# GpSimd and ScalarE compute a graph layer's score columns, and VectorE adds the attention mask in 12 of 32 banks

## The edit

- The two graph columns: GpSimd multiplies `rows` by w1 and w2 in four instructions of 128x512 a graph, and ScalarE sums each product of 256 with a copy that accumulates, eight a graph. Before, VectorE did both in eight multiply-and-reduce instructions of 128x256.
- `ADDED` has 12 entries instead of 8, so 20 instead of 24 mask matmuls are left for a graph.
- The beginning: the stages run from -3 to 20 instead of -4 to 19; the adjacency of graph 0 is loaded ahead of Wv, and the remaining weights after q and k of the first group are stacked; the two fills of `k_st` and the `spread` columns stand in stage 0 ahead of the first maximum, and `take_fold` after its twentieth.
- All five lists of calls, and `M_ORDER`, are in a new order. The lists of TensorE, and those of GpSimd and ScalarE apart from the new calls, are left out below.

```diff
-FIRST, LAST = -4, 20
+FIRST, LAST = -3, 21
...
         M_ORDER = (
-            ("v", 1, 0), ("av", 0, -3), ("den", 0, -1), ("f2", 0, -2), ("av", 1, -3), ("qk", 0, 1),
-            ("max", 0, 0), ("qk", 1, 1), ("v", 0, 1), ("pT", 0, -2), ("pT", 1, -2), ("den", 1, -1),
-            ("pT", 2, -2), ("pT", 3, -2), ("qk", 2, 1), ("wo", 0, -1), ("wo", 1, -1), ("max", 1, 0),
-            ("qk", 3, 1),
+            ("qk", 3, 0), ("v", 1, 0), ("av", 0, -3), ("den", 0, -1), ("f2", 0, -2), ("av", 1, -3),
+            ("max", 0, 0), ("qk", 0, 1), ("qk", 1, 1), ("v", 0, 1), ("pT", 0, -2), ("den", 1, -1),
+            ("pT", 1, -2), ("pT", 2, -2), ("qk", 2, 1), ("pT", 3, -2), ("max", 1, 0), ("wo", 0, -1),
+            ("wo", 1, -1),
         )
         m_use, m_taken = {}, []
         for s in range(FIRST, LAST):
@@ -171,7 +172,7 @@
                     m_taken.append((name, i, s + off))


-        ADDED = (3, 7, 11, 15, 19, 23, 27, 31,)
+        ADDED = (1, 3, 7, 9, 11, 15, 17, 19, 23, 25, 27, 31,)
...
 # sync (the DMA queue)
+            def load_rest():
+                weight(g_p[:, 3, :], W1, d_wrest)
+                sp.dma_start(wo[:], Wo.rearrange("(c p) o -> p c o", p=P)).then_inc(d_wrest, 16)
+                sp.dma_start(ab_col[:, 0, :], a1).then_inc(d_wrest, 16)
+                sp.dma_start(ab_col[:, 1, :], a2).then_inc(d_wrest, 16)
+                for c in range(FT):
+                    sp.dma_start(ab_col[:, 2, c:c + 1], bv[c * P:(c + 1) * P].rearrange("(p a) -> p a", a=1)).then_inc(d_wrest, 16)
+                sp.dma_start(bo_row, bo.rearrange("(a d) -> a d", a=1)).then_inc(d_wrest, 16)
...
                 if b == 0 and i == 1:
+                    load_rest()
                     load_next(1)
-                if b == 0 and i == 3:
-                    sp.wait_ge(c_zero, 1)
-                    sp.wait_ge(c_bias, 3)
-                    for r, part in ((0, b_high), (1, b_low)):
-                        sp.dma_start(bias_rows[r:r + 1, 0, :].bitcast(F32), part.bitcast(F32)).then_inc(d_rows, 16)

...
+                if b == 0 and g == 1:
+                    sp.wait_ge(c_zero, 1)
+                    sp.wait_ge(c_bias, 3)
+                    for r, part in ((0, b_high), (1, b_low)):
+                        sp.dma_start(bias_rows[r:r + 1, 0, :].bitcast(F32), part.bitcast(F32)).then_inc(d_rows, 16)
...
             weight(g_p[:, 0, :], Wq, d_wqk)
             weight(g_p[:, 1, :], Wk, d_wqk)
             sp.dma_start(bq_col[:], bq).then_inc(d_wqk, 16)
             sp.dma_start(bk_col[:], bk).then_inc(d_wqk, 16)
+            sp.dma_start(adj_in[:], adj[0].rearrange("(t p) m -> p t m", p=P)).then_inc(d_adj, 16)
             weight(g_p[:, 2, :], Wv, d_wv)
-            weight(g_p[:, 3, :], W1, d_wrest)
-            sp.dma_start(wo[:], Wo.rearrange("(c p) o -> p c o", p=P)).then_inc(d_wrest, 16)
-            sp.dma_start(ab_col[:, 0, :], a1).then_inc(d_wrest, 16)
-            sp.dma_start(ab_col[:, 1, :], a2).then_inc(d_wrest, 16)
-            for c in range(FT):
-                sp.dma_start(ab_col[:, 2, c:c + 1], bv[c * P:(c + 1) * P].rearrange("(p a) -> p a", a=1)).then_inc(d_wrest, 16)
-            sp.dma_start(bo_row, bo.rearrange("(a d) -> a d", a=1)).then_inc(d_wrest, 16)
-            sp.dma_start(adj_in[:], adj[0].rearrange("(t p) m -> p t m", p=P)).then_inc(d_adj, 16)

             for s in range(FIRST, LAST):
-                load_xT(s + 4); stack(s + 3, 1); load_rows(s + 1); load_adjT(s + 3); stack_max(s + 2, 1)
-                stack(s + 3, 2); store(s - 1); stack(s + 3, 3); load_adj(s + 4); stack_max(s + 3, 0)
-                stack(s + 4, 0)
+                load_adj(s + 2); load_xT(s + 3); stack_max(s + 1, 0); stack(s + 2, 0); stack(s + 2, 1)
+                load_rows(s); load_adjT(s + 2); stack_max(s + 1, 1); stack(s + 2, 2); stack(s + 2, 3)
+                store(s - 2)
...
 # gpsimd
+            def graph_product(b, t):
+                if not here(b):
+                    return
+                pool.wait_ge(x1_done, b * NT + t + 1)
+                if b == 0:
+                    pool.wait_ge(c_w12, 1)
+                else:
+                    pool.wait_ge(pT_ready, b * NT)
+                pool.tensor_tensor(g_p[:, t, :].rearrange("p (k d) -> p k d", k=2),
+                                   rows[b % 2][:, t:t + 1, :].to_broadcast([P, 2, D]), w12[:],
+                                   ALU.mult).then_inc(prod_done, 1)
...
+                graph_product(s - 3, 0); graph_product(s - 3, 1); add_keys(s - 2, 3, 2); graph_product(s - 3, 2)
+                add_keys(s - 2, 3, 3); graph_product(s - 3, 3); split_xT(s); add_keys(s - 2, 5, 0)
+                add_keys(s - 2, 5, 1); low_max(s - 1, 0); add_keys(s - 2, 5, 2); add_keys(s - 2, 5, 3)
...
 # scalar
+            def graph_column(b, t, k):
+                if not here(b):
+                    return
+                act.wait_ge(prod_done, b * NT + t + 1)
+                if b > 0:
+                    act.wait_ge(f2_ready, b)
+                part = g_p[:, t, k * D:(k + 1) * D]
+                act.activation(part, part, ACT.Copy, accum_out=f_col[:, k, t:t + 1]).then_inc(f_done, 1)
...
+                normalise1(s - 1, 1); graph_column(s - 1, 0, 0); weights(s, 4, 1); graph_column(s - 1, 0, 1)
+                split_xT(s + 2); weights(s, 4, 2); take_v(s + 1, 1); graph_column(s - 1, 1, 0)
+                graph_column(s - 1, 1, 1); weights(s, 4, 3); graph_column(s - 1, 2, 0)
+                graph_column(s - 1, 2, 1); weights(s, 5, 0); weights(s, 5, 1); graph_column(s - 1, 3, 0)
+                graph_column(s - 1, 3, 1); divide(s - 2, 0); weights(s, 5, 2); leaky(s - 1, 0); leaky(s - 1, 1)
+                high_max(s + 1, 0); weights(s, 5, 3); weights(s, 6, 0)
...
 # vector, in mask_graph
+                if b > 2:
+                    dve.wait_ge(gmax_done, (b - 2) * NT)
...
-            def graph_column(b, i, k):
-                if not here(b):
-                    return
-                n = 4 * i + k
-                t = n // 2
-                dve.wait_ge(x1_done, b * NT + t + 1)
-                if n == 0 and b > 0:
-                    dve.wait_ge(f2_ready, b)
-                    dve.wait_ge(pT_ready, b * NT)
-                if b * 2 * NT + n >= 2:
-                    dve.wait_ge(f_done, b * 2 * NT + n - 1)
-                hold(dve, held_dve)
-                dve.tensor_tensor_reduce(g_p[:, 0, (n % 2) * D:(n % 2 + 1) * D], rows[b % 2][:, t, :],
-                                         w12[:, n % 2, :], 1.0, 0.0, ALU.mult, ALU.add,
-                                         f_col[:, n % 2, t:t + 1]).then_inc(f_done, 1)
...
-            def take_fold():
+            def clear_rows():
                 dve.memset(k_st[0][3 * HD:KR, :, :].bitcast(F32), -1.0)
                 dve.memset(k_st[1][3 * HD:KR, :, :].bitcast(F32), -1.0)
+                dve.wait_ge(d_wrest, 112)
+                dve.wait_ge(c_pool, 1)
+                for k in range(3):
+                    for c in range(FT):
+                        n = FT * k + c
+                        dve.tensor_scalar(spread[:, n * P:(n + 1) * P], ones[:], ab_col[:, k, c:c + 1], None,
+                                          ALU.mult).then_inc(c_spread, 1)
+            def take_fold():
                 dve.wait_ge(c_fold, 1)
-                dve.tensor_copy(w12[:], o_bank[0][:].rearrange("p (k d) -> p k d", k=2))
+                dve.tensor_copy(w12[:], o_bank[0][:].rearrange("p (k d) -> p k d", k=2)).then_inc(c_w12, 1)
...
+                maximum(s - 1, 31); normalise(s - 2, 1); add_mask(s - 1, 2, 1); moments2(s - 4, 0)
+                if s == 0:
+                    clear_rows()
+                low_part(s, 2); maximum(s, 0); maximum(s, 1); moments2(s - 4, 1); add_mask(s - 1, 2, 3)
+                maximum(s, 2); residual(s - 2, 0); maximum(s, 3); moments1(s - 2, 0); maximum(s, 4)
+                residual(s - 2, 1); moments1(s - 2, 1); maximum(s, 5); add_mask(s - 1, 3, 3); maximum(s, 6)
+                low_part(s, 3); maximum(s, 7); maximum(s, 8); add_mask(s - 1, 4, 1); maximum(s, 9); mask_keys(s)
+                maximum(s, 10); graph_invert(s - 3); maximum(s, 11); add_mask(s - 1, 4, 3); maximum(s, 12)
+                maximum(s, 13); maximum(s, 14); turn_sums(s - 1, 0); maximum(s, 15); maximum(s, 16)
+                add_mask(s - 1, 5, 3); maximum(s, 17); graph_maximum(s - 2, 0); invert(s - 1, 0)
+                graph_maximum(s - 2, 1); maximum(s, 18); add_mask(s - 1, 6, 1); maximum(s, 19)
+                turn_back(s - 1, 0); graph_maximum(s - 2, 2); normalise(s - 1, 0)
+                if s == 0:
                     take_fold()
-                maximum(s + 1, 0); moments1(s - 1, 0); add_mask(s, 2, 3)
+                maximum(s, 20); graph_maximum(s - 2, 3); add_mask(s - 1, 6, 3); maximum(s, 21)
+                mask_graph(s + 1); elu_low(s - 3, 0); maximum(s, 22); low_part(s + 1, 0); maximum(s, 23)
```

(110 more changed lines are left out.)

## The program it belongs to

```python
# layer 1, per graph: H=8 heads, HD=32
q, k, v = x@Wq + bq, x@Wk + bk, x@Wv + bv
logits = where(adj > 0, q@k.T / sqrt(HD), -1e9)       # per head
x = layernorm(x + relu((softmax(logits)@v)@Wo + bo))
# layer 2
h = x @ W.T
e = leaky_relu(h@a1 + (h@a2).T, 0.2)                  # 512x512
x = layernorm(x + elu(softmax(where(adj == 0, -1e9, e)) @ x))
```

## The kernel as it stood

| | before |
|---|---|
| time, median of 3 | 961.98 us (959.82 to 962.3) |
| profiled execution, its own time | 959.76 us |
| its span in the trace | 958.0 us |
| mean granted TensorE clock | 0.977 of full speed |
| TensorE busy | 889.6 us, 93% |
| VectorE busy | 842.7 us, 88% |
| ScalarE busy | 610.7 us, 64% |
| GpSimd busy | 624.4 us, 65% |
| DMA queue for tensors | 110.91 MB, 58.0% of 16 engines' span |

### Its profile

One profiled execution on the slowest core, in us unless ns is written; L12 is line 12 of the kernel. 1 busy time (PEld: TensorE's weight loads), 2 busy tenths in 40 slices (PEclk: granted clock), 3 DMA queues, 4 the chain that ended last, 5 costly groups with the idle time before them and its releaser, 6 DMA issues. The chain is left out here.

```text
span 958.0 us, 16570 instructions
## 1 busy us (share of the span) xinstructions
PE 889.6 (93%) x4716; PEld 563.7 (59%) x4716; DVE 842.7 (88%) x2183; ACT 610.7 (64%) x1201; POOL 624.4 (65%) x568
## 2 busy tenths in 40 slices
PE   4388999999999999999999999999999999999754
PEld 3254555766666665766666665766666665745343
DVE  4687898999998999999999999999999999988752
ACT  1035557576767767576767767576767767576754
POOL 1026867777685867877685867877685867868611
PEclk9589999999999999999999999999999999999997
DMA  7578775656576675556576685655576674611001
GB/s 170 114 147 134 152 149 98 120 100 132 121 146 133 114 171 92 139 106 134 119 146 133 112 172 93 140 107 131 121 145 134 113 169 74 139 18 46 14 31 44
DMA packets 68684, 111.97 MB, mean 117 GB/s; under 512 B 5617, under 2 KB 23282, under 8 KB 68594
## 3 DMA queue, kind: packets, MB, share of 16 engines
q1 hardware_dynamic: 68594, 110.91, 58.0%
HBM read 51.65 MB, written 8.39 MB: 63 GB/s over the span
## 5 line engine op out<-in xcount | busy, mean ns | idle before, releaser
L439 ACT ACTIVATE probs<-score_bank 128x512 f32<-128x512 f32 x512 | 298.2, 598 | 160.1 <-PE score_bank L866 82.6
L590 DVE CUSTOM_DVE_ANT_0 a_bank<-a_bank,mask_a 128x512 f32<-128x512 f32 x512 | 353.2, 692 | 37.4 <-PE a_bank L840 34.8
L321 POOL TENSOR_TENSOR psums<-psums,probs 128x512 f32<-128x512 f32 x256 | 341.5, 1361 | 5.1 <-ACT probs L439 5.1
L317 POOL TENSOR_TENSOR psums<-probs 128x512 f32<-128x512 f32 x128 | 188.9, 1502 | 164.0 <-PE m_bank L892 148.4
L866 PE MATMUL score_bank<-q_st,k_st 98*128 98x512 f32 x512 | 278.2, 545 | 2.2 <-ACT probs L439 2.1
L840 PE MATMUL a_bank<-k_st,q_st 96*128 96x512 f32 x512 | 227.1, 445 | 26.7 <-DVE maxes L590 17.4
L840 PEld LDWEIGHTS a_bank<-k_st,q_st 96*128 96x128 f32 x512 | 98.4, 192 | 108.8 <-DVE maxes L590 63.8
L865 PE MATMUL score_bank<-mask_t,ident_bf 128*128 128x512 bf16 x384 | 149.0, 388 | 2.9 <-ACT probs L439 2.6
L882 PE MATMUL o_bank<-probs,v 128*32 128x512 f32 x1024 | 136.9, 607 | 0.7 <-ACT probs L439 0.7
L940 PE MATMUL m_bank<-rows,g_pT 128*128 128x256 f32 x512 | 122.0, 383 | 0.8 <-ACT g_pT L489 0.8
L866 PEld LDWEIGHTS score_bank<-q_st,k_st 98*128 98x128 f32 x512 | 100.6, 196 | 31.2 <-issue 11.7
(11 more groups left out here) (98 smaller groups left out, 1388.5 us busy)
## 6 DMA issues: line engine op xcount, KB each, us to landing
adj_in<-in_adj SPq DMA_DIRECT2D x16, 1024.0 KB, 8.5
q_st<-q_h SPq DMA_DIRECT2D x64, 256.0 KB, 7.1
k_st<-k_h SPq DMA_DIRECT2D x64, 256.0 KB, 5.6
adj_in<-in_adjT SPq DMA_DIRECT2D x16, 1024.0 KB, 5.2
xT_in<-in_xT SPq DMA_DIRECT2D x16, 512.0 KB, 7.7
q_st<-q_l SPq DMA_DIRECT2D x32, 256.0 KB, 6.7
k_st<-k_l SPq DMA_DIRECT2D x32, 256.0 KB, 7.0
rows<-in_x SPq DMA_DIRECT2D x16, 512.0 KB, 3.9
```

What stands on the lines that cost most here:

```text
L317: pool.tensor_tensor(psums[:, j, :], probs[(u - 1) % 2][:, j, :], probs[u % 2][:, j, :], ALU.add).then_inc(add_done, 1)
L321: pool.tensor_tensor(psums[:, j, :], psums[:, j, :], probs[u % 2][:, j, :], ALU.add).then_inc(add_done, 1)
L439: act.activation(probs[u % 2][:, j, :], score_bank[c % 2][:], ACT.Exp, scale=SCALE).then_inc(exp_done, 1)
L590: dve.tensor_tensor_reduce(a_bank[n % 2][:], a_bank[n % 2][:], mask_a[b % 2][:, t, :], 1.0, -3.0e38, ALU.add, ALU.max, maxes[:, t, h:h + 1 ...
```

## Expected

TensorE was taken to bound the steady state. From 962 us, 14.7 for mask matmuls and 8 for the beginning were subtracted and 4 for new waits added: 943 us, range 930 to 960.

## Measured

| | before | after |
|---|---|---|
| time, median of 4 | 962.14 us (959.82 to 963.36) | 1041.62 us (1037.63 to 1042.73) |
| span of the profiled execution | 958.0 us | 1035.9 us |
| mean granted TensorE clock | 0.977 | 0.939 |
| TensorE busy | 889.6 us, 93% | 919.9 us, 89% |
| VectorE busy | 842.7 us, 88% | 879.5 us, 85% |

A forecast was written before the change was run, and what follows sets the result against it.

The forecast's parts named there:

- TensorE is the bound, and four mask matmuls are worth 0.92 us a graph.: Steady state: TensorE always busy; four fewer mask matmuls a graph, 0.23 us each, save 14.7 us over 16 graphs.
- VectorE gets 2.8 us and loses 4.7 us, so it has more room.: VectorE per graph: four more mask additions cost 2.8 us, eight graph-column instructions taken away save 4.7 us.
- GpSimd's and ScalarE's new work fits their idle time.: Per graph, GpSimd's four products (5.7 us) and ScalarE's eight sums (5.4 us) fit idle time; neither becomes the bound.
- The first maximum near 31 us, 8 us of it reach the end.: Beginning: without the weight fold ahead, VectorE's first maximum starts near 31 instead of 40.39 us, saving about 8 us.
- The strongest way to a slower kernel: Four more ScalarE waits for VectorE's added banks, 4.9 us a graph, a third reaching TensorE: near 973 us; slower 0.08.

## Looking back

### Why the prediction was wrong

The forecast was 943 us (930 to 960), faster; the kernel takes 1041.6 us, 8.1% more.

**Main cause.** GpSimd's long sums hold up instructions of VectorE: those with two inputs from SBUF, and some with one input and the output there (a negation, a conversion of a mask). The new order moved the four masked maxima of the graph layer out of GpSimd's pause, and two of them, with additions, a mask conversion and the negation, beside its sums: the maxima rose from 0.69 to 1.21 us as a mean (two at about 0.65 and two at about 1.77), the negation of 4 columns from 0.63 to 1.18 us. VectorE then is full for some 19 us of a graph (busy 19.00 of 19.00 us, TensorE 16.71), TensorE idles, and behind it its clock falls to half in most graphs. With GpSimd's sums cut to 8 of 512 columns (called thin sums below) and everything else as changed, a graph fell from 59.1 to 53.1 us and the kernel to 951 us, with TensorE busy without a gap. With the maxima alone made free of their second operand it took 1001 us. With GpSimd's new products taken away it stayed at 1036 us, so the load that the change puts on GpSimd is not the cause. In the new order the four additional banks have a part in the loss only together with the hold-up: with them taken back the kernel took 1010 us, and with all twelve and thin sums 951. That it is the timing of the sums against VectorE's calls is read from the two timelines and from what these runs exclude.

The Trainium skill, page "SBUF — State Buffer", section "SBUF: two separate sides", says that VectorE and GpSimd share one pair of ports, an exclusive lock that one of them holds for a whole instruction, and that VectorE needs it in a two-port mode or, against a GpSimd instruction that reads SBUF, with two inputs from SBUF. GpSimd's sums read SBUF, and the trace agrees: 1.74 us for a two-input maximum that started 0.07 us behind a sum of GpSimd, 0.68 us for the next instruction with an input in PSUM, and 0.66 us as a mean for the one-input maxima that were put in the same place in another run.

**"TensorE is the bound, and four mask matmuls are worth 0.92 us a graph."** The price of the matmuls was right as long as TensorE is the bound: with thin sums a graph takes 53.1 instead of 53.9 us. That TensorE stays the bound, with VectorE in the clear, was the step that failed. In 300 us (5.1 graphs) of the changed kernel TensorE was idle for 16.8 us, 3.3 us a graph, and its mean granted clock of 0.95 is by estimate worth another 15 / 5.1 = 3.0 us; together about the 6.0 us that lie between 53.1 and 59.1.

**"VectorE gets 2.8 us and loses 4.7 us, so it has more room."** The term was summed from the durations of the kernel before, as if they belonged to the instructions. They depend on what GpSimd does meanwhile. Four of its groups alone grew by 4.2 us a graph, and its busy time per graph rose from 51.1 to 274.5 / 5.08 = 54.0 us instead of falling to 49. With thin sums it did fall, to 48.7 us: the forecast amount of work was nearly right, and the hold-up is what was missing. Averages over a graph also hid that the room was no longer where it was needed.

**"GpSimd's and ScalarE's new work fits their idle time."** True of the amounts: the products take 4 x 1.28 = 5.1 us a graph (5.7 forecast) and the sums 8 x (0.41 + 0.19) = 4.8 us (5.4 forecast), and between 200 and 800 us no wait is for a sum or product of GpSimd. What was left out is that a busy GpSimd is not neutral to VectorE.

**"The first maximum near 31 us, 8 us of it reach the end."** The first half nearly held: 32.7 instead of 40.4 us. The second did not: at the fourth graph the changed kernel was 1.0 us behind. With thin sums 5.8 us were left there, so most of this loss too goes with GpSimd's long sums. The end had no term of its own in the sum: behind the last graph's first maximum it grew by 14.5 us, and by 6.7 us with thin sums. Part of it is the chain of the graph columns over two engines: from the start of the last graph's normalisation to its first leaky scores it took 4.7 us before, 7.8 with thin sums and 11.1 in the changed kernel.

**The strongest way to a slower kernel**, ScalarE's waits for added banks with an end near 973 us, named a symptom that did appear: these waits rose from 3.8 to 65.6 / (600 / 59.1) = 6.5 us a graph. But with thin sums the same 12 banks cost 1.7 us a graph of such waits, so in the changed kernel most of them come with the held-up VectorE. In the old order it is otherwise: with the four banks put into it and nothing else changed, the kernel took 1072 us although the graph layer's maxima stayed at 0.69 us, and ScalarE waited 116 of 600 us for added banks. Why they are so dear there was read from the waits and not tested; with the graph columns moved as well, the old order took 1165 us. Left open too: whether moving the graph layer's maxima back into GpSimd's pause in the new order gives the time back; this was not tried.

### What to carry to other kernels

Before a call is moved on VectorE, look at whether its instructions have all their inputs in SBUF, and at what GpSimd does beside their new place; where it is busy there, cost them at the longest duration seen beside it (1.8 us here), not at the mean. Where an engine has 3 us in 57 free, a sum over the whole stage says too little: find the stretch in which several engines are full, since a gap of TensorE there can be paid twice, once idle and once at half clock. Keep long GpSimd instructions and VectorE's instructions with two inputs from SBUF apart in time, or give the latter one operand from PSUM; that the first brings the time back was not tried here.

### What the runs showed of the hardware

- A VectorE negation of 4 columns (SBUF to SBUF) took 0.16 us in the kernel with thin sums and up to 1.25 us in the changed one, beside GpSimd's long sums.
- GpSimd's sum of 128x512 takes 1.28 us as a median and up to 2.28 us in the changed kernel, and the hold-up works both ways: a sum that began at 482.29 us, while VectorE's conversion of a mask ran from 481.54 to 483.43, took 2.27 us. A transposition by VectorE from SBUF to SBUF, with one operand, stayed at 0.71 us beside GpSimd's sums.
- TensorE's granted clock was 1.00 while it was busy for 1.97 of 3 us, and 0.52 and 0.50 in the 6 us behind, though it was busy for 2.69 and 3.00 of 3 us there; it was 0.84 in the 3 us after that.
